# Moving the keys' placing and the third group's routes across a stage boundary, with the turned x in other storage

## The chip, the cores and the metric

The kernel runs on one core of one Trainium2 chip. The metric is the device time of one execution in microseconds (us), lower is better. A core has five engines with instruction streams of their own: TensorE (PE: matmuls, with the weight load, PEld, beside it), VectorE (DVE), ScalarE (ACT), GpSimd (POOL) and SyncE (SP, which here only issues DMAs). They are kept in step by semaphores. Data lies in SBUF (on-chip memory with 128 partitions) and matmul results in PSUM banks.

## The reference, cut to what matters

Four layers act on x of shape (8, 256, 128), each with a residual:

```python
x = x + _L0_xattn_ref(_layernorm(x), ctx_768, ...)   # attention, 16 heads of 64
x = x + _L0_ffn_ref(_layernorm(x), ...)              # 8 experts, top 2
x = x + _L1_xattn_ref(_layernorm(x), ctx_768, ...)   # attention, 16 heads of 8
x = x + _L1_ffn_ref(_layernorm(x), ...)              # quantized feed-forward
```

The second layer is the one at the change:

```python
gate_scores = softmax(einsum('btd,ed->bte', x, Wg))
topk_val, topk_idx = top_k(gate_scores, 2)
topk_val = topk_val / (topk_val.sum(-1) + EPS)
comb = (one_hot(topk_idx, E) * topk_val[..., None]).sum(-2)
for e in range(E):
    a, b = split(einsum('btd,hd->bth', x, W1[e]) + b1[e], 2)
    out = out + (einsum('bth,dh->btd', a * sigmoid(b), Wo) + bo) * comb[..., e:e + 1]
```

In the third layer the keys are k = layernorm(ctx) @ k_w + k_b, and the queries come from the x that the experts leave.

## The kernel before, in words

The 2048 tokens are 16 tiles of 128 (NT = 16, numbered t). The program is three blocks, one after the other; at the end of a block all five engines meet at a barrier. The first block is the first attention. The second, which is called the middle stage here, goes through steps i = 0 to 22. At step i it projects the attention's output of tile i - 1, normalizes it (L1060, z1), turns it (PE L871), splits it in two halves (ACT L966, DVE L1078) and computes the gate's logits of tile i - 4 (PE L877 to L879, read by ACT at L975). Beside it the weights of the experts are turned, and the context's keys are computed as k_hi and k_lo in `ctx_halves`.

The top-2 weights ("routes") are computed by DVE for groups of four tiles. `route_part(dve, n, part)` holds part `part` of group `n` (0 to 3). Part 0 subtracts the largest logit (L780, L782), after which ACT takes the exponential (L944). Parts 1 to 6 (L787 to L825) find the two largest of the eight and write `gate`. Parts 7 to 10 (L830) add the experts' output bias to `xres`, one tile each. The semaphore `route` counts these instructions, 15 for a group, and each instruction waits for the one before it by that count. In the middle stage groups 0, 1 and 2 are routed whole, in steps 7 to 18, and part 0 of group 3 stands in step 19. The other parts of group 3 are interleaved in the experts' stage, after the (tile, expert) pairs of the list `LATE_PARTS`.

SP's only work in the middle stage is at its end: it waits for the keys and issues 12 DMAs (L1145) that place the halves of the keys into `k_mask`, rows of `arena_o`.

The third block holds the experts' stage (tiles r = 0 to 15), then the second attention and the last feed-forward. For tile r and expert e PE runs three 128x512 matmuls into one of four banks (L1316 to L1318), ACT takes the sigmoid (L1540, two buffers `sig`), and DVE multiplies the two and the gate (L1711, "glu"). PE may not write bank e before the glu of the fourth expert before it is done. POOL adds the eight glus of a tile up (L1966, L1969, L1973, L1978 twice) into `mix`; PE turns it (L1338) and projects it (L1352) in the next tile, and DVE adds it to `xres` (L1741). Two and more tiles later the result is normalized (DVE L1731), turned (PE L1360), copied by ACT to `z2_t` (L1562), and the queries are computed from it (PE L1345). SP places them (L1203) by 12 DMAs for each of the eight batches. PE's first score maximum (L1386) comes in tile 12 and waits for the placed keys.

`z2_t` uses the storage of the keys, `ctx_halves`, so its first write waits for the keys' placing (`k_placed`). `o_t` are the four storages wq_hi, wq_lo, wk_hi, wk_lo of the first attention's weights, used in the middle stage for the turned attention output and by nothing in the third block.

The order on every engine is written out by hand; there is no planner.

## Time and profile before

| what | us |
|---|---|
| median of three runs (lowest, highest) | 560.2 (559.2, 560.54) |
| the profiled execution | 558.7 |
| its span, first to last instruction | 557.0 |
| the middle stage's tail, PE without a full load to the first expert matmul | 289.4 to 297.75 |
| experts' stage, first expert matmul to the last glu | 297.75 to 401.6 |

Views used below: the timeline prints per line the start (us from the span's start), the duration, engine, source line, operation, output and input, and in brackets how long the engine had been idle and what released it. A duration there includes pipeline fill, so the next instruction of the engine may start before the end; "x4" is a run of four, with the duration from the first start to the last end. The windows view prints, for a stretch, its length, then busy time and instruction count of PE, PEld, DVE, ACT and POOL, then the granted TensorE clock (1.00 is 2.4 GHz, 0.50 is 1.2 GHz), the mean busy share of the DMA engines and GB/s. The waits view prints who waited for whom: total us, times, longest. The profile names tiles by the program's storage: `arena_o` is glu and other buffers, `arena_v` is sig, gate values and weights, `wide` is any PSUM bank.

### The profile page before, as it was taken

The page shows a single profiled execution, that of the slowest core. Times are in us where ns is not written, and L with a number is a line of the kernel's source. Part 1 is how long each engine was busy: PE and PEld are TensorE (multiplying, and loading weights), DVE is VectorE, ACT ScalarE, POOL GpSimd, SP SyncE. Part 2 cuts the span into 40 slices and gives each one's busy share as a digit, 9 for nine tenths or more (in the row PEclk, how much of TensorE's full clock was granted, in tenths as well). Part 3 has the DMA queues.
Part 4 walks back from the last instruction along what each step waited for, and adds up shares of the span by engine and source line. Part 5 has one row for each costly group of instructions (what it writes and reads, how often), then busy time and mean ns, then how long its engine had stood idle before and what let it go on. Part 6 is the DMA issues. An engine that isn't in the chain of part 4 may idle for free. (4 is left out here: it accounts for less than half of the span.)

```text
span 557.0 us, 15382 instructions
## 1 busy us (share of the span) xinstructions
PE 496.7 (89%) x5609; PEld 320.4 (58%) x5610; DVE 481.1 (86%) x1158; ACT 398.8 (72%) x863; POOL 335.7 (60%) x407
## 2 busy tenths in 40 slices
PE   3998999999999997998886999999989999999523
PEld 1556888888888876988772455555423333334203
DVE  4798999999999997858976999998888999997687
ACT  4898999999999995456443555555548888887843
POOL 2696888888888888556742788788644111113111
PEclk9999999999999999999997999999959999999775
DMA  9100000000113110000015300000000000000002
GB/s 218 51 3 1 8 7 8 3 14 8 41 41 86 33 46 17 2 0 2 2 18 59 40 5 19 18 17 18 15 6 14 12 6 3 2 4 1 0 0 76
DMA packets 13839, 12.85 MB, mean 23 GB/s; under 512 B 5115, under 2 KB 11270, under 8 KB 13670
## 3 DMA queue, kind: packets, MB, share of 16 engines
q1 hardware_dynamic: 13766, 11.88, 9.3%
q8 instruction: 45, 0.74, 0.6%
q14 instruction: 28, 0.23, 0.1%
HBM read 7.55 MB, written 1.05 MB: 15 GB/s over the span
## 5 line engine op out<-in xcount | busy, mean ns | idle before, releaser
L517 POOL TENSOR_TENSOR p_lo<-p,p_hi 128x512 f16<-128x512 f32 x123 | 142.2, 1157 | 24.8 <-ACT p L419 21.0
L1586 ACT ACTIVATE arena_v<-wide 128x512 f32<-128x512 f32 x128 | 76.3, 599 | 16.2 <-PE wide L1406 14.0
L1779 DVE TENSOR_REDUCE neg_max<-wide 128x2 f32<-128x512 f32 x128 | 84.2, 684 | 2.9 <-PE wide L1386 1.4
L417 ACT ACTIVATE p_hi<-wide 128x512 f16<-128x512 f32 x128 | 76.5, 598 | 11.2 <-PE wide L350 7.6
L534 DVE TENSOR_REDUCE neg_max<-wide 128x4 f16<-128x1024 f32 x64 | 78.3, 1224 | 4.6 <-PE wide L328 0.3
L1540 ACT ACTIVATE arena_v<-wide 128x256 f32<-128x256 f32 x128 | 49.0, 384 | 44.8 <-PE wide L1318 25.3
L419 ACT ACTIVATE p<-wide 128x512 f32<-128x512 f32 x128 | 77.1, 602 | 0.0
L1711 DVE SCALAR_TENSOR_TENSOR arena_o<-arena_v,gate,wide 128x256 f32<-128x256 f32 x128 | 58.5, 477 | 11.5 <-ACT arena_v L1540 9.2
L369 PE MATMUL wide<-arena_v,p_hi 128*128 128x65 f16 x512 | 54.6, 195 | 3.3 <-POOL p_lo L517 3.3
L373 PE MATMUL wide<-arena_v,p_lo 128*128 128x65 f16 x512 | 54.5, 194 | 0.0
L371 PE MATMUL wide<-arena_v,p_hi 128*128 128x64 f16 x512 | 54.4, 193 | 0.0
L1316 PE MATMUL wide<-arena_v,zt_halves 128*128 128x512 f16 x128 | 49.2, 385 | 4.8 <-PEq L836 3.0
L1386 PE MATMUL wide<-arena_o,arena_v 64*128 64x256 f16 x256 | 52.5, 289 | 1.0 <-DVE neg_max L1779 1.0
L2022 POOL TENSOR_TENSOR xres<-xres,y_norm 128x64 f32<-128x64 f32 x32 | 10.3, 320 | 70.3 <-DVE y_norm L1790 70.3
L1406 PE MATMUL wide<-arena_v,arena_o 64*128 64x256 f16 x256 | 51.0, 282 | 0.1
L369 PEld LDWEIGHTS wide<-arena_v,p_hi 128*128 128x128 f16 x512 | 46.7, 97 | 5.3 <-issue 2.9
L1317 PE MATMUL wide<-arena_v,zt_halves 128*128 128x512 f16 x128 | 49.0, 383 | 0.0
L1318 PE MATMUL wide<-arena_v,zt_halves 128*128 128x512 f16 x128 | 49.0, 383 | 0.0
L546 DVE TENSOR_TENSOR qk_lo<-wide,qk_hi 128x512 f16<-128x512 f32 x64 | 44.0, 687 | 5.6 <-ACT qk_hi L425 5.6
L371 PEld LDWEIGHTS wide<-arena_v,p_hi 128*128 128x128 f16 x512 | 47.1, 98 | 0.7
L373 PEld LDWEIGHTS wide<-arena_v,p_lo 128*128 128x128 f16 x512 | 47.0, 97 | 0.0
L1420 PE MATMUL wide<-arena_v,v_stage 128*32 128x256 f32 x512 | 41.3, 395 | 0.2 <-ACT arena_v L1586 0.2
(317 smaller groups left out, 1375.2 us busy)
## 6 DMA issues: line engine op xcount, KB each, us to landing
shift_rows<-neg_max_t SPq DMA_DIRECT2D x128, 0.5 KB
arena_v<-in_f_w SPq DMA_DIRECT2D x8, 256.0 KB, 2.9
arena_o<-ctx_halves SPq DMA_DIRECT2D x12, 128.0 KB
arena_v<-arena_o SPq DMA_DIRECT2D x96, 16.0 KB
out<-xres SPq DMA_DIRECT2D x4, 256.0 KB, 2.2
arena_o<-in_ctx_t SPq DMA_DIRECT2D x1, 768.0 KB, 5.8
xres<-in_x SPq DMA_DIRECT2D x1, 768.0 KB, 10.2
arena_v<-in_ctx_tok SPq DMA_DIRECT2D x4, 192.0 KB, 2.6
```

The source lines that it names most:

```text
L369: nc.tensor.matmul(dst, p_hi[:, ring, at:at + P], v_hi[:, tile, h, :], start=(k == 0), stop=False)
L371: nc.tensor.matmul(dst[:, 0:DH0], p_hi[:, ring, at:at + P], v_lo[:, tile, h, :], start=False, stop=False)
L373: last = nc.tensor.matmul(dst, p_lo[:, ring, at:at + P], v_hi[:, tile, h, :], start=False, stop=(k == QT - 1))
L417: nc.scalar.activation(p_hi[:, s % RING, cols], score_bank[s % 2][:, cols], ACT.Exp, scale=SCALE0)
L419: nc.scalar.activation(p32[:, s % 2, cols], score_bank[s % 2][:, cols], ACT.Exp, scale=SCALE0).then_inc(p32_ready, 1)
L517: nc.gpsimd.tensor_tensor(p_lo[:, s % RING, cols], p32[:, s % 2, cols], p_hi[:, s % RING, cols], ALU.subtract).then_inc(lo_ready, 1)
L534: nc.vector.tensor_reduce(neg_max[:, g, 0:8].rearrange("p (r j q) -> p r j q", r=2, j=2)[:, :, pp, :], max_bank[:, :].rearrange("p (r q k) ...
L1386: last = nc.tensor.matmul(max_home(s)[:, S * q:S * q + S], q_mix[rows, g, at + P * q:at + P * q + P], k_mask[rows, s % 2, g, at:at + S], s ...
L1406: last = nc.tensor.matmul(score_bank[s % 2][:, S * k:S * k + S], k_mask[rows, s % 2, g, at + P * k:at + P * k + P], q_mix[rows, g, at:at + ...
L1586: nc.scalar.activation(p1[:, s % RING1, :], score_bank[s % 2][:, :], ACT.Exp, scale=SCALE1).then_inc(p1_ready, 1)
L1711: nc.vector.scalar_tensor_tensor(glu[:, e, :], sig[:, e % 2, :], gate[:, bass.ds(k * 2 + r, 1), e:e + 1].rearrange("p a b -> p (a b)"), h_ ...
L1779: nc.vector.tensor_reduce(neg_max1[:, g, QT * j:QT * j + QT], max_home(s)[:, :].rearrange("p (q k) -> p q k", q=QT), AX.X, ALU.max, negate ...
```

## The change

1. SP's block with the 12 placing DMAs leaves the middle stage. The same 12 DMAs are now SP's first work in the third block; of their three waits only `keys_filled` remains, since the barrier covers the other two.
2. Group 2's parts 1 to 10 leave steps 16 to 18 of the middle stage. Parts 1 to 6 are now DVE's work before tile 0 of the experts' stage; parts 7 to 10 follow the glu of tile 0, expert 2. The count of `route` is adapted, since part 0 of group 3 now comes ahead of part 1 of group 2.
3. Group 3's part 1 follows the glu of expert 6 of tile 0, where it followed that of expert 5.
4. `z2_t` is in the four storages of `o_t`, in place of `ctx_halves`, and its first write no longer waits for `k_placed`.

```diff
@@ route_part
             at_start = 15 * n
+            if n == GATES - 2 and part > 0:
+                at_start += 1
+            if n == GATES - 1 and part == 0:
+                at_start = 15 * (GATES - 2) + 1
@@ middle stage, DVE
-                    if 0 <= n < GATES - 1 or n == GATES - 1 and stage == 0:
+                    if 0 <= n < GATES - 2 or GATES - 2 <= n < GATES and stage == 0:
                         for part in ROUTE_PARTS[stage]:
                             route_part(dve, n, part)
@@ middle stage, SP
-            @block.sync
-            def _(sp):
-                sp.wait_ge(keys_filled, 2 * GT)
-                sp.wait_ge(k_hi_ready, NT // 4)
-                for a in range(3):
-                    if a == 2:
-                        sp.wait_ge(k_lo_ready, NT // 4)
-                    half = (k_hi, k_hi, k_lo)[a]
-                    for j in range(4):
-                        sp.dma_start(k_mask[ROWS * j + DH1 * a:ROWS * j + DH1 * a + DH1, j % 2, :, :],
-                                     half[ROWS * j:ROWS * j + ROWS, :]).then_inc(k_placed, 16)
@@ third block, storage
-        z2_t = ctx_halves[:, :].bitcast(F32)
+        z2_t = [half for two in o_t for half in two]
+
+        def z2_turned(columns, at):
+
+            return z2_t[at // 4].rearrange("p c q -> p (c q)")[:, P * (at % 4):P * (at % 4) + columns]
@@ PE, query
-                    nc.tensor.matmul(q_bank[:, 0:S], q_arr[:, :], z2_t[:, S * n:S * n + S], start=True,
+                    nc.tensor.matmul(q_bank[:, 0:S], q_arr[:, :], z2_turned(S, QT * n), start=True,
@@ ACT, second_out
-                    if t == 0:
-                        act.wait_ge(k_placed, 192)
                     act.wait_ge(z2t_done, t + 1)
-                    nc.scalar.activation(z2_t[:, P * t:P * t + P], q_bank[:, S:S + P], ACT.Copy).then_inc(z2t_read, 1)
+                    nc.scalar.activation(z2_turned(P, t), q_bank[:, S:S + P], ACT.Copy).then_inc(z2t_read, 1)
@@ experts' stage, DVE
-                LATE_PARTS = [(0, 5), (1, 3), (2, 4), (4, 4), (5, 3), (6, 4), (7, 4), (8, 4), (9, 4), (10, 4)]
+                LATE_PARTS = [(0, 6), (1, 3), (2, 4), (4, 4), (5, 3), (6, 4), (7, 4), (8, 4), (9, 4), (10, 4)]
@@ after the glu of (r, e)
+                            if (r, e) == (0, 2):
+                                for part in range(7, 11):
+                                    route_part(dve, GATES - 2, part)
@@ DVE, ahead of the tiles
+                for part in range(1, 7):
+                    route_part(dve, GATES - 2, part)
                 for r in range(NT):
                     tile(0, r)
@@ third block, SP
+                sp.wait_ge(keys_filled, 2 * GT)
+                for a in range(3):
+                    half = (k_hi, k_hi, k_lo)[a]
+                    for j in range(4):
+                        sp.dma_start(k_mask[ROWS * j + DH1 * a:ROWS * j + DH1 * a + DH1, j % 2, :, :],
+                                     half[ROWS * j:ROWS * j + ROWS, :]).then_inc(k_placed, 16)
                 sp.wait_ge(slots_filled, GT)
```

On DVE, at the end of the middle stage, the kernel before has this from the last step with a projection (L1060 to L1070) on; the rows between L803 and L823, more of the same routes, are left out:

```order
508 L1078 TENSOR_TENSOR zt_halves<-wide,zt_halves 128x128 [waits z1_hi_ready]
509 L787 TENSOR_REDUCE arena_v<-arena_v 128x4 [waits prob_ready]
...
514 L1060 TENSOR_SCALAR z<-xres,mv,rstd 128x127 [waits z1t_done,rs1]
515 L1078 TENSOR_TENSOR zt_halves<-wide,zt_halves 128x128 [waits z1_hi_ready]
516 L801 TENSOR_TENSOR arena_v<-arena_v 128x256 [waits route]
...
522 L1078 TENSOR_TENSOR zt_halves<-wide,zt_halves 128x128 [waits z1_hi_ready]
...
528 L830 SCALAR_TENSOR_TENSOR xres<-fbo_bc,arena_v,xres 128x128 [waits ld_f0,route] x4
529 L780 TENSOR_REDUCE logit_max<-arena_v 128x4 [waits logits_read]
530 L782 TENSOR_TENSOR arena_v<-arena_v,logit_max 128x32 [waits route]
```

In the changed kernel the same place on DVE reads (its line numbers are 4 higher here, L1064 is L1060):

```order
508 L1082 TENSOR_TENSOR zt_halves<-wide,zt_halves 128x128 [waits z1_hi_ready]
509 L1064 TENSOR_SCALAR z<-xres,mv,rstd 128x127 [waits z1t_done,rs1]
510 L1082 TENSOR_TENSOR zt_halves<-wide,zt_halves 128x128 [waits z1_hi_ready] x2
511 L784 TENSOR_REDUCE logit_max<-arena_v 128x4 [waits logits_read]
512 L786 TENSOR_TENSOR arena_v<-arena_v,logit_max 128x32 [waits route]
513 L840 UNCONDITIONAL_BRANCH
514 L1665 UNCONDITIONAL_BRANCH [waits barrier_Pool_Activation_PE_DVE_SP_release]
```

Nothing of group 2's routes is left between the last two tiles' halves, and only part 0 of group 3 stands ahead of the barrier. The head of the experts' stage on DVE before:

```order
533 L1675 MEMSET z 128x2
534 L1711 SCALAR_TENSOR_TENSOR arena_o<-arena_v,gate,wide 128x256 [waits sig_ready] x6
535 L787 TENSOR_REDUCE arena_v<-arena_v 128x4 [waits prob_ready]
536 L789 RECIPROCAL arena_v<-arena_v 128x4 [waits route]
537 L791 TENSOR_TENSOR arena_v<-arena_v 128x32 [waits route]
538 L1711 SCALAR_TENSOR_TENSOR arena_o<-arena_v,gate,wide 128x256 [waits sig_ready] x2
```

And in the changed kernel (L1705 is the glu, L834 is L830, L791 to L795 are L787 to L791):

```order
515 L1669 MEMSET z 128x2
516 L791 TENSOR_REDUCE arena_v<-arena_v 128x4 [waits prob_ready]
...
531 L829 TENSOR_TENSOR gate<-arena_v 128x32 [waits weights_scaled]
532 L1705 SCALAR_TENSOR_TENSOR arena_o<-arena_v,gate,wide 128x256 [waits sig_ready] x3
533 L834 SCALAR_TENSOR_TENSOR xres<-fbo_bc,arena_v,xres 128x128 [waits ld_f0,route] x4
534 L1705 SCALAR_TENSOR_TENSOR arena_o<-arena_v,gate,wide 128x256 [waits sig_ready] x4
535 L791 TENSOR_REDUCE arena_v<-arena_v 128x4 [waits prob_ready]
536 L793 RECIPROCAL arena_v<-arena_v 128x4 [waits route]
537 L795 TENSOR_TENSOR arena_v<-arena_v 128x32 [waits route]
538 L1705 SCALAR_TENSOR_TENSOR arena_o<-arena_v,gate,wide 128x256 [waits sig_ready]
```

Sixteen instructions now stand ahead of the first glu, four after the third, and group 3's part 1 is one glu later. On SP the 12 DMAs of the placing crossed the barrier and stand directly ahead of the first queries' placing.

## Rows read from the trace of the kernel before

**Rows 1.** Windows view, two stretches of the experts' stage.

```profile
297.70:305.00 7.30, 7.25 (x28) 3.04 (x29) 3.79 (x10) 4.35 (x9) 2.03 (x2) 0.81 0.51 57
...
350.00:360.00 10.00, 9.91 (x51) 5.22 (x50) 9.41 (x28) 5.72 (x17) 8.52 (x11) 1.00 0.05 15
```

**Rows 2.** Waits view, 297 to 405 us, PE's weight loads of experts.

```profile
PEld wide L1316 <- DVE arena_o L1711: 6.4, 12, 1.3
```

**Rows 3.** Timeline of PE around the barrier.

```profile
292.38 0.30 PE L871 MATMUL wide<-ident,z 128*128 128x128 f32 x1 [1.43 <-DVE zt_halves L1078]
...
294.52 0.19 PE L877 MATMUL wide<-wgt_hi,zt_halves 128*128 128x8 f16 x1 [1.78 <-DVE zt_halves L1078]
...
297.75 0.59 PE L1316 MATMUL wide<-arena_v,zt_halves 128*128 128x512 f16 x1 [2.99 <-PEq L836]
```

**Rows 4.** Timeline of SP, the last two of the 12 placing DMAs.

```profile
295.50 1.37 SPq L1145 DMA_DIRECT2D arena_o<-ctx_halves  x2
```

**Rows 5.** Timeline of ACT at the end of the middle stage.

```profile
292.72 0.28 ACT L966 ACTIVATE zt_halves<-wide 128x128 f16<-128x128 f32 x1 [1.44 <-PE wide L871]
...
294.80 0.18 ACT L975 ACTIVATE arena_v<-wide 128x8 f32<-128x8 f32 x1 [1.73 <-PE wide L879]
296.69 0.23 ACT L944 ACTIVATE arena_v<-arena_v 128x32 f32<-128x32 f32 x1 [1.72 <-DVE arena_v L782]
```

**Rows 6.** Timeline of DVE at the end of the middle stage.

```profile
290.37 0.18 DVE L787 TENSOR_REDUCE arena_v<-arena_v 128x4 f32<-128x32 f32 x1
...
291.70 0.34 DVE L1060 TENSOR_SCALAR z<-xres,mv,rstd 128x127 f32<-128x127 f32 x1
291.95 0.28 DVE L1078 TENSOR_TENSOR zt_halves<-wide,zt_halves 128x128 f16<-128x128 f32 x1
292.15 0.41 DVE L801 TENSOR_TENSOR arena_v<-arena_v 128x256 f32<-128x256 f32 x1
292.49 0.42 DVE L803 TENSOR_TENSOR arena_v<-arena_v 128x256 f32<-128x256 f32 x1
292.94 0.43 DVE L808 TENSOR_TENSOR arena_v<-arena_v 128x256 f32<-128x256 f32 x1
...
294.18 0.28 DVE L1078 TENSOR_TENSOR zt_halves<-wide,zt_halves 128x128 f16<-128x128 f32 x1
...
295.17 1.16 DVE L830 SCALAR_TENSOR_TENSOR xres<-fbo_bc,arena_v,xres 128x128 f32<-128x128 f32 x4
296.25 0.18 DVE L780 TENSOR_REDUCE logit_max<-arena_v 128x4 f32<-128x32 f32 x1
296.46 0.19 DVE L782 TENSOR_TENSOR arena_v<-arena_v,logit_max 128x32 f32<-128x32 f32 x1
```

**Rows 7.** Timeline of POOL: last power of the middle stage, first mixing.

```profile
290.67 0.57 POOL L1018 TENSOR_TENSOR rstd<-var_eps,minus_half 128x1 f32<-128x1 f32 x1
...
302.87 1.27 POOL L1966 TENSOR_TENSOR arena_o<-arena_o 128x512 f32<-128x512 f32 x1 [11.63 <-DVE arena_o L1711]
304.24 1.27 POOL L1969 TENSOR_TENSOR arena_o<-arena_o 128x512 f32<-128x512 f32 x1
```

**Rows 8.** Timeline of DVE, first tile of the experts' stage.

```profile
299.64 0.48 DVE L1711 SCALAR_TENSOR_TENSOR arena_o<-arena_v,gate,wide 128x256 f32<-128x256 f32 x1 [1.80 <-ACT arena_v L1540]
...
302.31 0.48 DVE L1711 SCALAR_TENSOR_TENSOR arena_o<-arena_v,gate,wide 128x256 f32<-128x256 f32 x1 [0.17 <-ACT arena_v L1540]
...
304.43 1.12 DVE L791 TENSOR_TENSOR arena_v<-arena_v 128x32 f32<-128x32 f32 x1
305.47 2.93 DVE L1711 SCALAR_TENSOR_TENSOR arena_o<-arena_v,gate,wide 128x256 f32<-128x256 f32 x6
```

**Rows 9.** Windows view, single microseconds in which the clock changed.

```profile
293.00:294.00 1.00, 0.00 (x0) 0.00 (x0) 0.93 (x3) 0.07 (x1) 0.00 (x0) 0.85 0.63 66
...
300.00:301.00 1.00, 1.00 (x5) 0.34 (x3) 0.20 (x2) 0.38 (x1) 0.00 (x0) 0.74 0.35 37
```

**Rows 10.** Timeline of SP, the first placing of queries.

```profile
330.02 14.89 SPq L1203 DMA_DIRECT2D arena_v<-arena_o  x15
```

## The prediction, made before the changed kernel was timed

> **What bounds the kernel now.** The views were read in this order: the windows of the experts' stage, the waits in it, then the timelines of all engines around the barrier ahead of it, and last the start of that stage on DVE and POOL.
>
> The experts' stage is balanced. Over ten microseconds PE is busy for 9.9 and DVE for 9.4 at the full clock [rows 1], and what PE waits for is a glu that DVE is late with: 6.4 us in 12 waits [rows 2]. So work that is moved to DVE inside this stage is paid for wherever DVE is the later of the two. At its head things are otherwise. In the first 7.3 us DVE is busy for only 3.8, and PE runs part of them at half clock [rows 1]. There is room there for moved work.
>
> The barrier ahead of it is held by two things at once. PE's last gate matmul is at 294.52 and its first expert matmul at 297.75, after 2.99 us of rest [rows 3]. SP's last placing DMA ends its issue at 295.50 + 1.37 = 296.87 [rows 4]. ACT's exponential for group 3 ends at 296.69 + 0.23 = 296.92 [rows 5], and it waited for DVE, which is busy with group 2's routes from 290.37 to 296.25 [rows 6]. Taking away one of the two holders alone leaves the other within 0.05 us of it. The change takes both. From 296.92 to PE's start it is another 0.83, which stays.
>
> **The middle stage's end, term by term.** SP falls out of the barrier altogether. On DVE the chain that is left goes through the last two tiles:
> - L1060 of the last tile stood at 291.70 behind routes [rows 6]. It needs POOL's power, which ends at 290.67 + 0.57 = 291.24 [rows 7], so it can start at 291.3. L1078 follows 0.25 later, as before, at 291.55.
> - From that L1078 to PE's turn of the last tile it was 292.38 - 291.95 = 0.43, and from there to ACT's copy 0.34 [rows 3, 5, 6]. That gives 292.32, and with ACT's 0.28 and a hand-over of 0.04 the last L1078 at 292.64, where it was at 294.18.
> - From L1078 to the gate matmul 0.34, to ACT's read of the logits 0.28, its duration 0.18 [rows 3, 5]: 293.44. Then DVE's L780 and L782 (0.21 apart), 0.23 to ACT's exponential and its 0.23 [rows 5, 6]. With 0.04 for the hand-over ahead of L780 the end is 294.15.
>
> The stage thus ends 296.92 - 294.15 = 2.77 us earlier, and the first expert matmul is at 294.98. Were this all, the gain would be 2.8.
>
> **The head of the experts' stage.** Parts 1 to 10 took DVE from 290.37 to 296.25, that is 5.88, less what lay between them: L1060 (0.25) and L1078 twice (0.20 each) [rows 6]. That is 5.23, of which the four bias additions of parts 7 to 10 are 296.25 - 295.17 = 1.08, and parts 1 to 6 are 4.15. Two gaps grow. An instruction that waits for the result of the one ahead starts 0.45 after it (L803 to L808), and one that doesn't 0.34 (L801 to L803) [rows 6]. L801 and L818 were ahead of their turn because other work stood between; the first costs 0.11 more and I take the same for the second, 0.22 in all. So parts 1 to 6 cost 4.37.
>
> They start with the stage, at about 295.08, and the first glu follows at 299.45. Before, it was at 299.64 [rows 8], and DVE had waited for PE at half clock and ACT. So 4.37 us of moved work leave the first glu 0.2 earlier instead of 2.8: some 2.6 of the gain are spent. After it DVE no longer waits for each sigmoid. A run of six glus took 2.93, or (2.93 - 0.48) / 5 = 0.49 from one to the next [rows 8]. The third is at 300.43. The next instruction enters some 0.08 before a glu's end, as L803 does behind L801 [rows 6], so parts 7 to 10 run from 300.83 to 301.91. The fourth glu is at 301.91, before at 302.31 [rows 8]: 0.40 earlier.
>
> PE has filled its four banks by then. It starts at 294.98, and its fifth expert needs the first glu's end, 299.93. At half clock three matmuls take about 1.3, and four experts are done by about 299.2, so PE rests for 0.7 to 1.0, which costs nothing as DVE is later.
>
> **The one stall at that place.** L791 took 1.12 at 304.43, and it took 0.2 in the middle stage. It began 0.19 after POOL's L1969 and ended with it (305.51 and 305.55) [rows 7, 8]. In the changed kernel L1969 follows the fourth glu by 304.24 - 302.31 = 1.93, at 303.84, and ends at 305.11. L791 follows it by three glus of 0.49, 0.40 and two short instructions of some 0.2, about 2.3, at 304.2. It again begins after L1969 and ends with it. The glu behind it starts at 305.07, before at 305.47 [rows 8]. But it is now the eighth and not the seventh, because part 1 was moved behind one more glu. So DVE is ahead by 0.40 + 0.49 = 0.89. POOL's chain for tile 0 is 0.40 ahead. Tile 0's sum is turned after the sixth expert of tile 1, and POOL's end at 307.5 is just in time for PE there. From the second tile on every engine does what it did, 0.9 us earlier.
>
> The rule behind that stall is in the Trainium skill, "SBUF — State Buffer", section "Who interferes with whom": a VectorE instruction with two SBUF inputs and a GpSimd instruction that reads SBUF share a read interface, and whichever comes first holds it to its end. The trace agrees with 1.12 against 0.2 us. It would speak against moving routes into a stage where POOL mixes. Parts 1 to 10 of group 2 are placed ahead of POOL's first mixing (302.87 before, 302.47 now), so by it none of the sixteen plus four is blocked.
>
> **The other parts of the change.** The 12 DMAs now begin at about 295.1 in place of 288.3. At about 0.66 each SP issues them for 8 us, with nothing behind them but the first queries' placing at 330.02 [rows 10]. Their 1.57 MB at 57 GB/s [rows 1] take some 27 us, so they land at about 323. That leaves 6 us to the queries on the same queue and far more to the first maximum in tile 12. Without this cover each microsecond of lateness would be paid in full by PE there. `z2_t` in other storage changes no instruction's size; its removed wait was met long before. Both cost nothing. The two constants in the count of `route` add no instruction.
>
> **The sum.** -2.77 (barrier) + 1.88 (moved work that isn't hidden) = -0.89 us. On the profiled execution's 558.7 that gives 557.8. The median of the three runs is 1.5 above that execution, so the forecast is 560.2 - 0.9 = 559.3.
>
> **Rivals.**
> - *DVE slips past POOL.* If L791 starts ahead of L1969 it costs 0.2 and not 1.12, and DVE gains another 0.9. It needs to be 0.3 to 0.4 earlier than worked out, or L1969 later. PE can use little of this in tile 1, since POOL's sum comes at 307.5, but later it takes back part of the 6.4 us that it waits for DVE [rows 2]. The total is then -1.3 to -2.2, at 558.0 to 558.9. The shorter hand-overs in the middle stage than I took would have the same effect. For it speaks that the forecast rests on a margin of 0.36 us; against it that the margin before was 0.19 and held. Chance 0.25.
> - *The stage ends little earlier, and the moved work is paid.* The break-even is 1.88: the barrier must come that much earlier or the kernel is slower. The chain L1060, PE, ACT, L1078, PE, ACT, L780 has ten hand-overs, worked out from rows in which some engines were ahead already. If each took 0.1 more, or SP or another engine reaches the barrier late for a reason that the trace hides behind the present end, the stage ends 1.8 or less earlier. With no gain at the barrier at all the time would be 560.2 + 1.9 = 562.1, and half-way 560.7. This is also the case in which the change doesn't do what it says. Chance 0.06.
> - *The clock.* PE's clock fell to half in the microsecond from 293, while PE did next to nothing, and came back in the one from 300, after PE had worked without a pause since 297.75 [rows 3, 9]. In the changed kernel it should come back at about 297.7 and then rest for up to 1 us at 299. If it ran at half clock through experts 5 to 8 instead, each would take about 0.64 more, 2.6 in all. Some 1.0 of that is hidden, since PE waits for the fourth and the eighth glu, and the sum is -0.9 + 1.6 = +0.7, at 560.9. Against it: at full clock PE rested 1.3 us at the longest wait for a glu, without a fall in the stretches read [rows 1, 2]. Chance 0.06.
>
> The Trainium skill, "TensorE: Matmul & The Clock Gate", section "What's actually happening", says that the default state is the throttled one and that activity lifts it; by that the pause is a risk at all. By that rule the pause is a risk at all; here PE rested and its clock stood at full, as far as the rows go.
>
> **How the numbers follow.** The forecast, -0.4 to -1.3 around 559.3, has 0.63. The range of 8 in 10 takes in the faster rival and the lower half of the slower ones: 557.9 to 560.8. Within 0.3% of 560.2, which is about what a measurement here can tell from no change, is 558.5 to 561.9. The forecast lies inside it, by 0.8 us. Of the faster rival the greater half lies below 558.5, and a little of the forecast does if several hand-overs are shorter: faster 0.24. Slower than 561.9 needs a barrier that hardly moves: 0.05. The rest, 0.71, is no difference.
>
> **What would show it.** The profile of the changed kernel should have: PE's first expert matmul at about 295.0; sixteen route instructions in 4.4 us and the first glu at about 299.5; PE resting about 1 us ahead of the fifth expert; the four bias additions at about 0.27 each, then the fourth glu at 301.9; L791's counterpart again 1 us long and ending with POOL's second mixing at 305.1; the clock at full from about 297.7; the placing done by 323; and a last glu 0.9 us earlier than 401.6. The prediction is wrong if the first matmul comes later than 296, if any of the sixteen is longer than in the middle stage, or if L791's counterpart is short.

## The result, and the profile after

| | before | changed |
|---|---|---|
| median of 20 runs each, us | 559.39 | 558.07 |
| ratio of the times | | 0.9967, 95% interval 0.9955 to 0.9979 |
| second comparison (12 and 21 runs), us | 559.69 | 557.96 |
| its ratio | | 0.9962, interval 0.9947 to 0.9976 |
| profiled execution, us | 558.7 | 557.5 |
| its span, us | 557.0 | 555.8 |

By the ratios the change makes the kernel faster by 0.33%, or 1.8 us, and by 2.1 us in the second comparison; the medians by themselves are 1.3 and 1.7 us apart. The forecast was 0.9. The direction was right and the size was half of what the ratios show. "No difference", within 0.3%, had a chance of 0.71, and 0.33% with an interval of 0.21 to 0.45% lies just beyond it. One of the 20 executions of the changed kernel took 1175.87 us, in a slow state, and is in none of the ratios.

Line numbers of the changed kernel differ by -6 to +4: L1312 to L1314 are the experts' matmuls, L1705 the glu, L1536 the sigmoid, L834 the bias addition. All its events up to the last residual addition of the middle stage (DVE L1065, L1069 after) come 0.30 us earlier than in the profile of before (289.14 against 289.44), a drift between two executions that no edit made. So distances from that addition are compared below:

```profile
289.44 0.29 DVE L1065 TENSOR_TENSOR xres<-wide,xres 128x128 f32<-128x128 f32 x1 [0.21 <-PE wide L860]
```

```profile
289.14 0.29 DVE L1069 TENSOR_TENSOR xres<-wide,xres 128x128 f32<-128x128 f32 x1 [0.21 <-PE wide L864]
```

The timelines of the changed kernel around the barrier, first PE, then ACT, then SP (columns as in [rows 3] to [rows 5]):

```profile
291.67 0.30 PE L875 MATMUL wide<-ident,z 128*128 128x128 f32 x1 [1.01 <-DVE zt_halves L1082]
...
292.66 0.18 PE L881 MATMUL wide<-wgt_hi,zt_halves 128*128 128x8 f16 x1 [0.64 <-DVE zt_halves L1082]
...
294.12 0.59 PE L1312 MATMUL wide<-arena_v,zt_halves 128*128 128x512 f16 x1 [1.23 <-PEq L840]
```

```profile
293.58 0.23 ACT L948 ACTIVATE arena_v<-arena_v 128x32 f32<-128x32 f32 x1 [0.48 <-DVE arena_v L786]
294.08 1.28 ACT L1536 ACT_TABLE_LOAD   x1 [0.27 <-PEq L840]
```

```profile
294.06 9.03 SPq L2050 DMA_DIRECT2D arena_o<-ctx_halves  x12
```

ACT's exponential ends at 293.81, which with the 0.30 is 294.11; the prediction had 294.15. But PE's first expert matmul follows only 0.31 later, where [rows 3] and [rows 5] have 0.83 between the two. It is 3.33 us earlier than before by the distance (4.98 against 8.31), not 2.77.

The head of the experts' stage on DVE, and POOL's first two mixings (they answer to [rows 6] to [rows 8]):

```profile
294.15 0.19 DVE L791 TENSOR_REDUCE arena_v<-arena_v 128x4 f32<-128x32 f32 x1 [0.60 <-PEq L840]
...
298.45 0.19 DVE L829 TENSOR_TENSOR gate<-arena_v 128x32 f32<-128x32 f32 x1
298.56 1.46 DVE L1705 SCALAR_TENSOR_TENSOR arena_o<-arena_v,gate,wide 128x256 f32<-128x256 f32 x3
299.94 1.13 DVE L834 SCALAR_TENSOR_TENSOR xres<-fbo_bc,arena_v,xres 128x128 f32<-128x128 f32 x4
300.99 1.86 DVE L1705 SCALAR_TENSOR_TENSOR arena_o<-arena_v,gate,wide 128x256 f32<-128x256 f32 x4
...
303.19 1.02 DVE L795 TENSOR_TENSOR arena_v<-arena_v 128x32 f32<-128x32 f32 x1
304.13 2.45 DVE L1705 SCALAR_TENSOR_TENSOR arena_o<-arena_v,gate,wide 128x256 f32<-128x256 f32 x5
```

```profile
301.54 1.27 POOL L1965 TENSOR_TENSOR arena_o<-arena_o 128x512 f32<-128x512 f32 x1 [10.61 <-DVE arena_o L1705]
302.89 1.26 POOL L1968 TENSOR_TENSOR arena_o<-arena_o 128x512 f32<-128x512 f32 x1
```

The sixteen instructions take 298.56 - 294.15 = 4.41 us (predicted 4.37), the bias additions 1.05 (1.08), and the third instruction of group 3's part 1 begins 0.30 after POOL's second mixing and ends with it at 304.2. SP's 12 DMAs take 9.03 us to issue (predicted 8), and none of their traffic is left from 322 us on (predicted 323).

The windows view of single microseconds (columns as in [rows 1]; answers to [rows 9]), and the waits that answer to [rows 2]:

```profile
293.00:294.00 1.00, 0.00 (x0) 0.00 (x0) 0.38 (x2) 0.33 (x2) 0.00 (x0) 0.63 0.00 0
299.00:300.00 1.00, 1.00 (x3) 0.40 (x3) 0.88 (x4) 0.77 (x2) 0.00 (x0) 0.50 0.48 61
300.00:301.00 1.00, 1.00 (x6) 0.48 (x5) 1.00 (x6) 0.38 (x1) 0.00 (x0) 0.96 0.58 70
```

```profile
PEld wide L1312 <- DVE arena_o L1705: 7.8, 16, 1.3
```

The clock is at half until 300, 6.0 us after the first expert matmul, and not 2.8 as before. PE waits for glus 1.4 us longer in sum than before; 1.3 of that falls in the first 33 us of the stage (4.1 against 2.8), where DVE is now the later of the two.

The turn of tile 5's sum on PE, before and after:

```profile
341.01 0.38 PE L1338 MATMUL wide<-ident,mix 128*128 128x128 f32 x2
```

```profile
339.18 0.38 PE L1334 MATMUL wide<-ident,mix 128*128 128x128 f32 x2
```

It comes 51.57 us after the last residual addition before and 50.04 now, so 1.53 is won there. The last glu ends at 401.62 before and at 399.81 now, by distance 1.51 earlier: what is won at the head reaches the end of the experts' stage.

### The profile page after: what moved, and what is told of

Same layout as the page of the kernel before. It is cut to its first block and busy times, and to the rows that moved or that the text cites. A ratio compares the mean times of both kernels' runs of the same rounds, so it can differ in the third digit from the quotient of the medians.

```text
span 555.8 us, 15381 instructions
## 1 busy us (share of the span) xinstructions
PE 499.0 (90%) x5610; PEld 320.1 (58%) x5610; DVE 481.1 (87%) x1158; ACT 399.0 (72%) x863; POOL 335.8 (60%) x407
## 3 DMA queue, kind: packets, MB, share of 16 engines
HBM read 7.55 MB, written 1.05 MB: 15 GB/s over the span
## 5 line engine op out<-in xcount | busy, mean ns | idle before, releaser
L1580 ACT ACTIVATE arena_v<-wide 128x512 f32<-128x512 f32 x128 | 76.3, 599 | 16.6 <-PE wide L1402 13.7
L1536 ACT ACTIVATE arena_v<-wide 128x256 f32<-128x256 f32 x128 | 49.1, 384 | 46.5 <-PE wide L1314 24.2
L1705 DVE SCALAR_TENSOR_TENSOR arena_o<-arena_v,gate,wide 128x256 f32<-128x256 f32 x128 | 58.1, 476 | 8.4 <-ACT arena_v L1536 5.9
L1312 PE MATMUL wide<-arena_v,zt_halves 128*128 128x512 f16 x128 | 49.9, 390 | 3.2 <-DVE arena_o L1705 1.8
L1313 PE MATMUL wide<-arena_v,zt_halves 128*128 128x512 f16 x128 | 49.8, 389 | 0.0
L1314 PE MATMUL wide<-arena_v,zt_halves 128*128 128x512 f16 x128 | 49.6, 387 | 0.0
```

Of the source, the lines that this page charges most:

```text
L1580: nc.scalar.activation(p1[:, s % RING1, :], score_bank[s % 2][:, :], ACT.Exp, scale=SCALE1).then_inc(p1_ready, 1)
L1705: nc.vector.scalar_tensor_tensor(glu[:, e, :], sig[:, e % 2, :], gate[:, bass.ds(k * 2 + r, 1), e:e + 1].rearrange("p a b -> p (a b)"), h_ ...
```

## The experiments

"Head" is the start of the experts' stage. All kernels' distances are from the last residual addition of the middle stage in their own profile, in us. "Clock back" is how long after the first expert matmul it was at its full level; "kept" means that it never left it. "Tile 5" is PE's turn of tile 5's sum, from which on the order is the same everywhere. "Half clock later" is the sum of half-clock time between 398 and 428 us, where the experts' stage ends and the attention begins.

| kernel | first expert matmul | fourth glu | clock back | tile 5 | half clock later | ratio to before (interval) |
|---|---|---|---|---|---|---|
| before | 8.31 | 12.87 | 2.8 | 51.57 | 13.7 | |
| storage alone | 8.30 | 14.03 | 5.1 | 52.72 | 13.7 | 0.9997 (0.9983 to 1.0011) |
| placing alone | 7.79 | 13.42 | 4.9 | 52.12 | 13.7 | 0.9985 (0.9972 to 0.9997) |
| routes alone | 8.32 | 15.20 | 4.1 | 53.41 | 13.7 | 1.0023 (1.0010 to 1.0035) |
| changed | 4.98 | 11.85 | 6.0 | 50.04 | 17.1 | 0.9967 (0.9955 to 0.9979) |
| changed, again | 4.99 | 11.87 | 5.8 | 50.06 | 17.1 | 0.9962 (0.9947 to 0.9976) |
| before, clock kept | 8.31 | 11.51 | kept | 50.20 | 17.1 | 0.9963 (0.9952 to 0.9975) |
| the same, again | 8.30 | 11.50 | kept | 50.21 | 17.1 | 0.9969 (0.9954 to 0.9983) |
| changed, clock kept | 4.99 | 11.86 | kept | 50.07 | 17.1 | 0.9951 (0.9933 to 0.9969) |
| the same, again | 4.99 | 11.86 | kept | 50.06 | 17.1 | 0.9969 (0.9960 to 0.9979) |
| part 1 after expert 5 | 5.14 | 12.02 | 4.0 | 49.55 | 13.7 | 0.9953 (0.9938 to 0.9968) |
| routes in pauses, clock kept | 4.98 | 10.40 | kept | 48.61 | 13.6 | 0.9933 (0.9919 to 0.9947) |
| the same, part 1 after expert 5 | 4.99 | 10.41 | kept | 47.94 | 13.6 | 0.9925 (0.9910 to 0.9939) |
| the last without clock kept | 4.98 | 10.59 | 3.7 | 48.19 | 13.7 | 0.9934 (0.9921 to 0.9948) |

### Who held the barrier

**Placing alone.** The kernel before with SP's 12 DMAs behind the barrier and the new storage (cut out of the diff here, as in storage alone), but with the routes and `LATE_PARTS` as they were:

```diff
@@ middle stage
-            @block.sync
-            def _(sp):
-                sp.wait_ge(keys_filled, 2 * GT)
-                sp.wait_ge(k_hi_ready, NT // 4)
...
@@ third block, SP
+                sp.wait_ge(keys_filled, 2 * GT)
+                for a in range(3):
+                    half = (k_hi, k_hi, k_lo)[a]
...
                 sp.wait_ge(slots_filled, GT)
```

> The 12 placing DMAs are moved behind the barrier and the turned x has its new storage, but the routes stay in the middle stage as before. Theory A (the barrier ahead of the experts' stage was held by SP alone: from the end of its last DMA issue to the first expert matmul it was 0.88 us, while in the changed kernel it was only 0.31 us from ACT's last instruction to that matmul): ACT's exponential ends where it did, the first expert matmul follows it by 0.3 instead of 0.83, and the kernel is 0.5 us faster than before (ratio 0.999). Theory B (as predicted: SP and ACT held it equally, and the 0.83 behind them is the barrier's own): nothing moves by more than 0.1 us.

**Routes alone.** The changed kernel with the same 12 DMAs back in the middle stage.

> The changed kernel with the 12 placing DMAs back in the middle stage, so only the routes are moved. Both theories have SP hold the barrier at its old place, its last issue ending some 8 us after the keys are there, with the first expert matmul 0.88 us behind it; ACT is done 2.8 us earlier and waits. The moved work at the head is then paid in full: DVE's fourth glu comes 2.9 us later than in the changed kernel relative to the projection of the last tile, and the kernel is 1.5 to 2.0 us slower than before (ratio 1.003). If instead the routes were the main holder, as a rival, this kernel is faster than before by most of the gain of the whole change.

ACT and PE in the timeline of placing alone:

```profile
297.52 0.23 ACT L944 ACTIVATE arena_v<-arena_v 128x32 f32<-128x32 f32 x1 [1.71 <-DVE arena_v L782]
298.02 1.28 ACT L1532 ACT_TABLE_LOAD   x1 [0.27 <-PEq L836]
```

```profile
298.06 0.58 PE L1308 MATMUL wide<-arena_v,zt_halves 128*128 128x512 f16 x1 [2.46 <-PEq L836]
```

The routes still end where they did, and yet PE starts 0.52 us sooner: 0.31 behind ACT, as in the changed kernel. So 0.31 is what the barrier costs behind ACT, and in the kernel before the other 0.52 belonged to SP. SP's last issue ended 0.05 ahead of ACT by the rows, but what SP needed after it was longer; from its end to PE's first matmul it was 0.88. The measured 0.9985 (0.2 to 1.6 us by its interval) agrees with half a microsecond and is too coarse to show it by itself; the trace does.

In routes alone the first matmul stays at 8.32 while ACT has been waiting for 3.6 us:

```profile
293.97 0.23 ACT L948 ACTIVATE arena_v<-arena_v 128x32 f32<-128x32 f32 x1 [0.48 <-DVE arena_v L786]
297.79 1.28 ACT L1548 ACT_TABLE_LOAD   x1 [3.60 <-PEq L840]
```

The moved routes are then paid: 1.84 us at tile 5, 1.3 us in the ratio, a little less than the 1.5 to 2.0 expected. By the ratios the placing alone gains 0.8 us and the routes alone lose 1.3; together they gain 1.8 to 2.1.

**Storage alone.**

```diff
-        z2_t = ctx_halves[:, :].bitcast(F32)
+        z2_t = [half for two in o_t for half in two]
...
@@ second_out
-                    if t == 0:
-                        act.wait_ge(k_placed, 192)
...
```

> The kernel before with the turned x in the first weights' storage and without the wait for the keys' placing ahead of its first write, nothing else. As predicted, both cost and give nothing: the distances from the last residual addition of the middle stage to the first expert matmul (8.3 us) and to the turn of tile 5's sum (51.6 us, if the clock comes back as in the profile of before) are unchanged, and the time is within 0.3 us of before, or 0.7 at most by where the clock falls. Rival: the removed wait or the storage was part of the gain that the prediction missed, and the kernel is 0.5 to 1 us faster than before.

0.9997, from 1.0 us faster to 0.6 slower by its interval: the storage and its wait show no effect by themselves. The profile of this kernel is of more use for something else. Its head is, instruction for instruction, that of the kernel before, but its clock came back 5.1 us after the first expert matmul and not 2.8. The glus of its first tile:

```profile
297.48 0.48 DVE L1713 SCALAR_TENSOR_TENSOR arena_o<-arena_v,gate,wide 128x256 f32<-128x256 f32 x1 [1.80 <-ACT arena_v L1544]
298.76 0.48 DVE L1713 SCALAR_TENSOR_TENSOR arena_o<-arena_v,gate,wide 128x256 f32<-128x256 f32 x1 [0.80 <-ACT arena_v L1544]
300.04 0.48 DVE L1713 SCALAR_TENSOR_TENSOR arena_o<-arena_v,gate,wide 128x256 f32<-128x256 f32 x1 [0.80 <-ACT arena_v L1544]
301.31 0.48 DVE L1713 SCALAR_TENSOR_TENSOR arena_o<-arena_v,gate,wide 128x256 f32<-128x256 f32 x1 [0.80 <-ACT arena_v L1544]
```

They come every 1.28 us, the pace of three matmuls at half clock. The fourth is at 14.03, against 12.87 in the one profile of before that the prediction had, and tile 5's sum is 1.15 later.

### What the clock costs on either side

**Before, clock kept.** The kernel before with matmuls between the tail's steps whose result nobody reads; the wait ahead of them is for ACT to have read the PSUM bank that they write:

```diff
@@ middle stage, PE
+                    if i == NT + 1:
+                        pe.wait_ge(o_t_read, 2 * NT)
+                    if NT + 1 <= i < NT + 5:
+                        for _ in range((4, 5, 7, 10)[i - NT - 1]):
+                            nc.tensor.matmul(o_front[:, :], zt_hi[:, 0:P], w1t_hi[:, 0:512], start=True, stop=True)
```

> The kernel before with 26 matmuls of 128x512 on PE in the pauses of the middle stage's tail (4, 5, 7 and 10), whose result nobody reads, so that the clock is at its full level when the experts' stage starts. Nothing else is changed. Theory A (the kernel before pays for the clock's return, because its first glus wait for PE, while the changed kernel hides it behind the sixteen route instructions; its profile had the earliest return of those seen, 2.7 us after the first expert matmul, and 5 to 6 us were seen in others): the fourth glu comes some 0.9 us earlier relative to the first expert matmul than in the profile of before, and the time is 0.5 to 1.5 us less than before's. Theory B (the barrier alone made the part of the gain that the prediction missed): within 0.3 us of before.

> The kernel before with the clock kept over the barrier, once more, on the same chip as the next one. Turn of tile 5's sum 50.2 us after the last residual addition, as in its first run; 1.5 to 2.5 us faster than before.

**Changed, clock kept.** The same in the changed kernel, with (4, 4, 2, 4).

> The changed kernel with 14 matmuls of 128x512 on PE between the last tiles' gate matmuls (4, 4, 2 and 4), whose result nobody reads, to keep TensorE's clock at its full level over the barrier. In the changed kernel the clock came back 5.9 us after the first expert matmul, against 2.7 us before. Theory A (the head of the stage is bound by DVE with its sixteen route instructions, so half clock costs nothing): the first experts take 0.65 instead of 1.28 us each on PE, PE then waits for the first and the fourth glu, and the time is that of the changed kernel within 0.3 us. Theory B (the late clock is what keeps the gain down): 0.5 to 1.5 us faster than the changed kernel.

> The changed kernel with the clock kept, once more, for the comparison with the one before it: with no half clock at the head in either, what the change moves is only 8.3 to 5.0 us at the barrier against five microseconds of routes, and the two profiles so far are 0.13 us apart at tile 5's sum (50.20 and 50.07). Theory A (most of the change's gain is that the routes now run while PE is at half clock): the two are within 0.5 us of each other. Theory B (the change has its whole 1.9 us from the barrier, whatever the clock does): this one is 1.5 to 2 us faster than the one before it.

**Changed, again.**

> The changed kernel once more, for a comparison beside the others of this job: 1.2 to 2.2 us faster than before (ratio 0.996 to 0.998). Its first expert matmul follows ACT's last instruction of the middle stage by 0.3 us again; if the clock comes back at another time than 5.9 us after the first expert matmul, the first glus and the fourth are still at the same distance from the start of the stage.

It is 2.1 us faster than before, and all its distances are those of the first profile to 0.02 us.

The last residual addition and the turn of tile 5's sum in before, clock kept (50.20 apart), then the same in changed, clock kept (50.07 apart):

```profile
289.88 0.29 DVE L1070 TENSOR_TENSOR xres<-wide,xres 128x128 f32<-128x128 f32 x1 [0.21 <-PE wide L865]
...
340.08 0.38 PE L1343 MATMUL wide<-ident,mix 128*128 128x128 f32 x2
```

```profile
289.62 0.29 DVE L1074 TENSOR_TENSOR xres<-wide,xres 128x128 f32<-128x128 f32 x1 [0.21 <-PE wide L869]
...
339.69 0.38 PE L1339 MATMUL wide<-ident,mix 128*128 128x128 f32 x2
```

PE's and DVE's timelines of the changed kernel with the clock kept:

```profile
294.61 0.38 PE L1317 MATMUL wide<-arena_v,zt_halves 128*128 128x512 f16 x1 [0.35 <-PEq L840]
...
299.58 0.39 PE L1317 MATMUL wide<-arena_v,zt_halves 128*128 128x512 f16 x1 [2.23 <-DVE arena_o L1710]
...
302.01 0.39 PE L1317 MATMUL wide<-arena_v,zt_halves 128*128 128x512 f16 x1 [0.32 <-DVE arena_o L1710]
```

```profile
299.05 1.47 DVE L1710 SCALAR_TENSOR_TENSOR arena_o<-arena_v,gate,wide 128x256 f32<-128x256 f32 x3
300.43 1.13 DVE L834 SCALAR_TENSOR_TENSOR xres<-fbo_bc,arena_v,xres 128x128 f32<-128x128 f32 x4
301.48 1.86 DVE L1710 SCALAR_TENSOR_TENSOR arena_o<-arena_v,gate,wide 128x256 f32<-128x256 f32 x4
```

In the changed kernel the clock is worth nothing at the head: PE does the first four experts in 2.7 us and then rests 2.23 for DVE, and all distances are the same to 0.03 us. In the kernel before it is worth 1.37 us at tile 5 against the profile with the early return, and 2.5 against the head with the late one. The fourth glu of before, clock kept comes 1.36 earlier than before's (0.9 was expected), and by the ratios its two runs gain 2.1 and 1.7 us (0.5 to 1.5 was expected of the first). The first run of changed, clock kept had a ratio that would also have fitted a gain; the second, beside its counterpart, does not.

With the clock kept in both, the two kernels are equal: 50.20 and 50.06 at tile 5, and 0.9969 each on the same chip. So the barrier's 3.3 us are nearly all paid back in routes if PE is at full clock. Of the 1.53 us that the change wins at tile 5, then, 1.37 are won because the 4.4 us of routes now run while PE goes through its first experts at half clock, which the kernel before waited for.

### What else is at the head

**Part 1 after expert 5.**

```diff
-                LATE_PARTS = [(0, 6), (1, 3), ...
+                LATE_PARTS = [(0, 5), (1, 3), ...
```

> The changed kernel with group 3's part 1 after the glu of expert 5, as before, and not of expert 6. Theory A (whoever of DVE's third instruction of that part and POOL's second mixing starts first makes the other wait): that instruction now comes at about 302.7 us of the changed kernel's trace, 0.2 ahead of POOL's second mixing at 302.89, so it takes about 0.3 and not 1.02 us. DVE gains up to 0.7 us; PE, which waited 0.32 us for DVE there, can use 0.3 of it, and a later wait for DVE may shrink: 0 to 0.7 us faster than the changed kernel. Theory B (the stall is a matter of the place, and DVE is blocked by whichever mixing runs): it is 1 us long again, and the kernel is up to 0.5 us slower than the changed one.

DVE's third instruction of the part and POOL's second mixing:

```profile
304.60 0.19 DVE L795 TENSOR_TENSOR arena_v<-arena_v 128x32 f32<-128x32 f32 x1
```

```profile
304.69 1.27 POOL L1968 TENSOR_TENSOR arena_o<-arena_o 128x512 f32<-128x512 f32 x1
...
308.55 1.45 POOL L1965 TENSOR_TENSOR arena_o<-arena_o 128x512 f32<-128x512 f32 x1
```

It starts 0.09 ahead of the mixing and takes 0.19 us and not 1.02. At tile 5 it is 0.49 ahead of the changed kernel. That is 0.65 counted from the first expert matmul, which came 0.16 later in this profile, where the clock also fell to half 1.8 us earlier by distance. PE now waits 0.61 us for POOL's sum of tile 0, where it did not wait in the changed kernel, so not all of the 0.83 saved arrives. The Trainium skill ("SBUF — State Buffer", "Who interferes with whom") has the first of the two hold the shared interface; the pair of runs agrees, at 0.19 against 1.02 us.

**Routes in pauses.** Parts 1 and 2 of group 2 are put back into the middle stage, where DVE rests in the changed kernel for 0.83 and 0.79 us. The first two of the three kernels also have the matmuls of changed, clock kept, which the diff leaves out:

```diff
@@ route_part
-            if n == GATES - 2 and part > 0:
+            if n == GATES - 2 and part > 2:
                 at_start += 1
             if n == GATES - 1 and part == 0:
-                at_start = 15 * (GATES - 2) + 1
+                at_start = 15 * (GATES - 2) + 6
@@ middle stage, DVE
+                    if n == GATES - 2 and stage in (1, 2):
+                        route_part(dve, n, stage)
@@ ahead of the tiles
-                for part in range(1, 7):
+                for part in range(3, 7):
```

> The changed kernel with the clock kept as in the run before this job, and with parts 1 and 2 of group 2 back in the middle stage, in the pauses of 0.83 and 0.79 us that DVE has there in the changed kernel (before the last tile's normalization, and before its low half). The barrier should stay where it is, and the head has eleven route instructions in about 2.9 us and not sixteen in 4.4. Theory A (at the head DVE is the bound and PE and ACT are not, once the clock is kept): the first glu and the fourth come 1.4 us earlier, and the kernel is 1.0 to 1.4 us faster than the changed one (ratio to before 0.994 to 0.995). Theory B (DVE's earlier glus meet POOL or PE as the next bound): less than 0.5 us is left.

> As the run before it, with group 3's part 1 after the glu of expert 5, so that its third instruction comes before POOL's second mixing. By the run with that edit alone, DVE's 1.02 us there fall to 0.19, and 0.5 us of that reach the later tiles: 0.3 to 0.6 us faster than the run before it. If the stall only moves on to POOL's end of the first tile's sum, for which PE waits, nothing is gained.

> The fastest kernel so far (parts 1 and 2 of group 2 in DVE's pauses, group 3's part 1 after expert 5), but without the matmuls that keep the clock. Theory A (once DVE's head is 1.4 us shorter, PE at half clock is the next bound there): the first glu comes 1.4 us earlier than in the changed kernel, but the fourth and the seventh wait for PE, and the turn of tile 5's sum is 0.4 to 1.2 us later than the 47.9 us of the kernel with the clock kept. Theory B (half clock is hidden at this length too): within 0.2 us of it.

The barrier stays at 4.98 and the fourth glu comes 1.45 us earlier. At tile 5 it is 1.46 against the changed kernel with the clock kept, so nothing is lost on the way; the ratio gives 1.6 beside the changed kernel of the same comparison, and 1.0 to 2.0 against the other runs of the changed kernel, with the clock kept or not. With part 1 after expert 5 another 0.67 is gained, as the 0.65 above. Without the kept clock tile 5 is 0.25 later (48.19 against 47.94): PE at half clock has become the bound for the third glu. In the timeline of that kernel this glu waits for its sigmoid again:

```profile
297.73 0.87 DVE L1707 SCALAR_TENSOR_TENSOR arena_o<-arena_v,gate,wide 128x256 f32<-128x256 f32 x2
298.90 0.48 DVE L1707 SCALAR_TENSOR_TENSOR arena_o<-arena_v,gate,wide 128x256 f32<-128x256 f32 x1 [0.30 <-ACT arena_v L1538]
```

That is less than the 0.4 to 1.2 that one theory gave and a little more than the 0.2 of the other. In that profile the clock came back 3.7 us after the start, and not 6.0; how much a later return would cost there is open. The version with pauses, expert 5 and the kept clock is the fastest: 0.9925, 4.2 us less than before and 2.1 less than the changed kernel of the same comparison. The one without the extra matmuls is at 0.9934.

## Why the prediction was right or wrong, point by point

- **The chain that is left in the middle stage: right.** End at 294.15 predicted, 294.11 measured after taking out the drift.
- **"From 296.92 to PE's start it is another 0.83, which stays": wrong.** This is the first step that failed, and the one term of the sum that was mis-sized by more than 0.1 us. It is 0.31 behind ACT; 0.52 was SP's. The prediction saw two holders 0.05 apart by the end of their last instruction and took both to have the same way from there to the barrier. The same 0.88 of SP and 0.83 of ACT could have been read as one being the last and the other being done; the trace of before can't tell which, as both end there together. Gain at the barrier: 3.33, not 2.77.
- **The head, 4.37 us of routes, no stall by POOL: right** (4.41 and 4.44 from the first matmul to the first glu, predicted 4.47). The fourth glu is 1.02 earlier and not 0.40, the difference being the 0.56 of the barrier and 0.06.
- **The stall of L791 kept, and one glu won: right.** At the next part of group 3 (L797, L801 after) the distance from the last residual addition is 17.36 us and was 18.88: 1.52 earlier, predicted 0.89, again the 0.56 and a remainder of 0.07.
- **The baseline taken as fixed: the second step that failed.** "From the second tile on every engine does what it did" held for the experts' stage (1.53 ahead at tile 5, 1.51 at the last glu). But it compares with a profile in which the clock came back after 2.8 us, and the forecast put that gain on the median of other executions. The profiled execution took 558.7 us. Of 70 executions of the kernel before, taken with the experiments, 36 had a mean granted clock of 0.953 or more and took 559.4 on average, and 34 were below and took 560.6. That those with the lower clock are the ones with the late return at the head fits the size (1.2 us here, 1.15 in the profiles), but it is a guess: no profile of the kernel before itself shows it, and the mean clock doesn't say where the half clock lay. The profile of storage alone has the late return and yet a mean of 0.955 and the shortest time of its ten executions, 557.82 us; the 3.4 us at half clock near 222 us that the profile of before has are missing there. The loss of routes alone fits a mixture as well: by tile 5 it is 1.84 against the head with the early return and 0.69 against the late one, and 1.3 by the ratio. Since the changed kernel's head is indifferent to the return, its gain is larger against executions of before in which it is late.
- **Third rival, the clock: half right.** It did come back late, 6.0 us after the first matmul and not 2.7 as predicted; the pause of PE that was feared did not occur, since at half clock PE was busy until DVE came. And it cost nothing. The rival looked for the danger in the changed kernel, while the kernel before was the one that paid. The Trainium skill's sentence that activity lifts the throttle ("TensorE: Matmul & The Clock Gate", "What's actually happening") fits the kernels with the extra matmuls, at a granted clock of 1.00 through the tail and the head; the prediction should have asked what the same rule did to before.
- **First rival, DVE ahead of POOL: it did not happen** in the change (1.02 us, 0.30 after POOL). With one edit it does, and then 0.5 to 0.7 us are won, within the 0.4 to 1.3 that the rival gave.
- **Not foreseen: a part is given back at the other end.** At tile 5 the profile is 1.53 ahead by distance, the span 1.2 shorter, of which 0.3 is the drift. From tile 5's turn to the span's end it is 216.0 us before and 216.6 after. The half clock at the end of the experts' stage lasts 13.7 us before and 17.1 after. In the 14 profiles the part from tile 5's turn to the end is 215.7 to 216.1 us with 13.7 of half clock and 216.6 to 216.8 with 17.1, so 0.5 to 1.1 us of the gain depend on how long that stretch is in an execution. That the change itself lengthens it is not shown: before, clock kept has 17.1 too, and the changed kernel with part 1 after expert 5 has 13.7. The loss is made at that place: from the last glu's end to the start of the second attention's 33rd exponential (ACT L1586, L1580 after) it is 37.5 to 37.9 us in the eight profiles with the shorter stretch and 38.4 to 38.7 in the six with the longer one.

The windows view of the 30 us with that stretch, before and after; the clock, third number from the end, is 0.77 on average with 13.7 us at half, and 0.72 with 17.1:

```profile
398.00:428.00 30.00, 26.46 (x190) 9.93 (x188) 25.36 (x54) 16.98 (x41) 14.59 (x35) 0.77 0.04 12
```

```profile
398.00:428.00 30.00, 26.84 (x191) 9.79 (x188) 24.81 (x52) 16.81 (x40) 13.61 (x34) 0.72 0.04 11
```

The spans of the two profiles differ by 1.2 us, or 0.9 without the drift, which is the forecast's number. That is chance: 1.5 was won at the head, and 0.6 lost at the later stretch, which the forecast did not have.

The sum, by distances: 0.52 + 0.04 at the barrier were missed, 0.07 at the start of DVE and later, then up to 1.15 in those executions of before that regain the clock late, less about 0.6 where the later half-clock stretch is the long one. With half of the executions of before on either side this is 0.89 + 0.64 + 0.6 - 0.6 = 1.5, near the low end of what was measured (1.2 to 2.5 us by the interval), and 0.3 to 0.6 short of the 1.8 and 2.1 themselves. The shares of the last two terms are not measured. Six of the changed kernel's 31 executions took only 555.5 to 556.4 us, at mean granted clocks of 0.956 to 0.963, while none of 90 of the kernel before took less than 558.36. Those six make the average of the 31 lower by 0.5 us, about what the sum lacks. None of them was profiled, so where they win is open.

## What to carry to other kernels

When two engines reach a barrier within a tenth of a microsecond by their last instruction, the trace does not say which of them holds it: bound the gain by the shortest way from either to the first work behind (here it ranged over 0.5 us), or try each alone. Work that is moved behind a barrier is cheap if it lands where the next stage waits for something anyway, here PE at half clock; ask what the kernel before pays there, and whether that price is the same in every execution. A gain at one phase boundary can be partly taken back by a later half-clock stretch, so compare milestones between the phases and not only the spans.

## What the runs showed of the hardware that was not expected

- The way from an engine's last instruction to the first work behind a barrier differs: 0.30 to 0.31 us from the end of ACT's exponential to PE's first matmul in the nine profiles in which SP has no work there, 0.86 to 0.88 from the end of SP's last DMA issue in the five in which it has.
- TensorE's clock stood at half for 6.8 us around the barrier in the profiles of before and of the changed kernel, for 10.2 in the two with storage or placing alone, and for 3.4 in the last kernel of the table; it came back 2.8 to 6.0 us after PE had resumed continuous work. The same head thus differs by 1.15 us at tile 5.
- Fourteen matmuls of 128x512 in PE's pauses (changed kernel) and 26 (kernel before) held the clock at its full level over the barrier and delayed nothing: the first expert matmul stayed at 4.99 and at 8.31 us.
